# Score pair, transposed pair and masks of layer 0's attention, in another order on TensorE

## The chip, the cores and the metric

The kernel runs on one core of a Trainium2 chip. The metric is device time in microseconds: 8930.07 us is the median of three runs of the kernel before (8908.9 to 8934.11).

## The reference

A network of two layers is applied to 32 sequences of 512 tokens with 256 features:

- `x = x + attn0(layernorm(x))`: q and k come partly from a small compressed projection and partly from a rotary one, both through a gelu; 16 heads of 16 columns; scores `q k^T / 4` with a **causal mask** (a query sees only keys at or before it); softmax; times v; output projection.
- `x = x + ffn0(layernorm(x))`: a router, four experts, simple experts and a short convolution along the tokens.
- `x = x + attn1(layernorm(x))`: ordinary attention with 16 heads, **without a mask**.
- `x = x + ffn1(layernorm(x))`: activations against 2048 patterns, averaged over the sequence, then top-k selections on whole sequences.

## The kernel before

One loop of 34 **turns** does everything up to the averages of the last layer; a short tail does the top-k selections. A turn works on up to three sequences at once, each at another depth, so that PE, ACT and DVE always have something of another layer to do. What every engine does in a turn is one list, `ORDER`, written out by `order()`: 64 **steps**, k = 0 to 63, and between them the rest of the layers (`REST`: projections, layernorms, experts, `fills` for the patterns) by weights that spread it. Each engine walks the list in order and waits on semaphores where another one's result is needed; PE never passes an item.

A step has two items that always stand side by side:

- **t**, the transposed scores for the softmax, `("t", layer, half, group, key tile, pair)`: for a pair of heads, keys on the partitions, queries along the columns. ACT takes the exponential (L655) into `probs`, and `pv` (L1009) multiplies that with the values.
- **s**, the plain scores ten steps ahead, `("s", layer, half, pair, query tile)`: queries on the partitions. DVE takes the maximum of each row (L828). The maxima of eight such items are turned on PE (`m`), copied by ACT and sent by a DMA on SP's queue into two more rows of `q_stack`, so that t's matmul subtracts them.

Both are pairs of matmuls: side 0 works with partitions from 0 on, side 1 with partitions from 64 on, each on its own PSUM bank. Steps 0 to 31 of a turn are layer 0 for t, and steps 54 to 63 and 0 to 21 are layer 0 for s.

In layer 0 the scores are causal. Only the needed columns are made: t has 512, 384, 256 or 128 columns for key tile 0, 1, 2, 3, and s has 128, 256, 384 or 512 for query tile 0, 1, 2, 3. On the diagonal block of 128 columns a mask is then added by a matmul of a bfloat16 identity with a bfloat16 mask over all 128 partitions, one for each side: `mask_k` for t (L1082), `mask_q` for s (L1064). The last mask's end tells the reader (`ring_filled`) that the pair is there.

Four of PSUM's banks serve these items (`RING_BANKS["att"]`): two for t and two for s. So t of a step waits until ACT has read t of the step before, and s waits until DVE has read s of the step before (`wait_free`). PE's order in a layer 0 step is: wait, t pair, two masks, wait, s pair, two masks. In layer 1 it is: wait, t pair, wait, s pair.

In what follows t(k), s(k) and their masks are those of step k; `turn 10` is the one that begins at 2494.4 us. Other names: `n`, `y`, `o` are the turns and the projection that end an attention, `turn` transposes normed tokens, `fills` are two f32 products of 512 columns for ACT's gelu, `load` and `store_qk` move q and k through DRAM on SP's queue.

Of the kernel before, what the change touches and what calls it, by code (L numbers as in the profile page):

```python
# [14 lines left out]
P = 128  # L15
B, S, E = 32, 512, 256
# [14 lines left out]
SIDE = P // 2  # L31
PARTS = 3 * HD
# [113 lines left out]
ORDER = order()  # L146
# [110 lines left out]
def build_layers(nc, top, sem, acts_sum, ident, x, wpack, wff, cpack, rpack, rope, out):  # L257

    with ExitStack() as ctx:
# [10 lines left out]
        identb = sb("identb", [P, P], BF16)  # L270
        mask_q = sb("mask_q", [P, P], BF16)
# [113 lines left out]
        o_bank = ctx.enter_context(nc.psum_tensor("o_bank", [P, S], F32))  # L385

        ring_filled = sem("ring_filled")
        stack_free = sem("stack_free")
        behind_cleared = sem("behind_cleared")
        behind_stored = sem("behind_stored")  # L390

# [53 lines left out]
        def pair(use):  # L445
            return ring[:, PLACE[use]:PLACE[use] + 2, :]

        def wait_for(eng, sig, b, n):
            eng.wait_ge(sig.sem, sig.after(b, n))

        def wait_free(pe, b, *uses):

            for who in READ_BY:
                turns = [before(use)[who] for use in uses if who in before(use)]
                if turns:
                    turn, rank = max(turns)
                    wait_for(pe, ring_read[who], b, turn * ring_read[who].per + rank + 1)
# [59 lines left out]
        @block.sync  # L517
        def _(sp):
            with sp.Fori(0, TURNS) as b:
                def store_qk(layer, hf, k):  # L520

                    n = 2 * (1 - layer) + hf
                    sp.dma_start(qk_dram[layer, hf, 2 * k:2 * k + 2].rearrange("k p t -> p k t"),
                                 qk[:, 2 * k:2 * k + 2, :].bitcast(F32)).then_inc((q_stored, k_stored)[k].sem, SEM_DMA)

                for here, (kind, *i) in enumerate(ORDER):
                    if kind == "qk":
                        hf, k = i
                        wait_read(sp, b, ("qk", hf, k))
                        store_qk(1, hf, k)  # L530
                    elif kind == "split":
                        hf, k = i
                        wait_for(sp, qk_lo_made, b, 2 * hf + k + 1)
                        if (hf, k) == (0, 0):

                            wait_for(sp, stacked[1], b, 12)
                        store_qk(0, hf, k)
                    elif kind == "load":
                        layer, hf = i
                        last = (1 - layer, "t", hf, 1, TT - 1, 1)  # L540
                        n = 0 if (layer, hf) == (0, 1) else 2 * (1 - layer) + hf + 1
                        wait_full(sp, b, last, turn_of(last, here))
                        sp.sem_inc(stack_free, 1)
                        wait_for(sp, q_stored, b, n)
                        for blk, part in enumerate((0, 0, 1)):
                            for side in range(2):
                                r0 = side * SIDE + blk * HD
                                sp.dma_start(q_stack[r0:r0 + HD, hf, :, :].bitcast(F32),
                                             qk_dram[layer, hf, part].rearrange("(r p c) t -> p c r t", p=2, c=HD)[side])\
                                    .then_inc(stacked[hf].sem, SEM_DMA)  # L550
                        wait_for(sp, k_stored, b, n)
                        for blk, part in enumerate((2, 3, 2)):
                            for side in range(2):
                                r0 = side * SIDE + blk * HD
                                sp.dma_start(k_stack[r0:r0 + HD, hf, :, :].bitcast(F32),
                                             qk_dram[layer, hf, part].rearrange("(r p c) t -> p c r t", p=2, c=HD)[side])\
                                    .then_inc(stacked[hf].sem, SEM_DMA)
                    elif kind == "m":
                        layer, hf, g = i
                        wait_read(sp, b, (layer, "m", hf, g))  # L560
                        for side in range(2):
                            r0 = side * SIDE + PARTS
                            sp.dma_start(q_stack[r0:r0 + 2, hf, 2 * g:2 * g + 2, :].bitcast(F32),
                                         max_rows_sb[4 * side:4 * side + 4, :].bitcast(F32)).then_inc(max_rows.sem, SEM_DMA)
                    elif kind == "out":
                        done = (b + B - BEHIND) % B
                        wait_read(sp, b, ("o", 1, 1))
                        sp.dma_start(rows_of_x(out[done]), x_in[:, :, :]).then_inc(x_stored.sem, SEM_DMA)
                    elif kind == "res":
                        wait_for(sp, biased, b, 1)  # L570
                        wait_for(sp, res_loaded, b, 0)
                        sp.dma_start(res_dram, xr[:, :, :]).then_inc(res_stored.sem, SEM_DMA)
                    elif kind == "x_load":
                        new = b % B
                        wait_for(sp, x_stored, b, 1)
                        wait_for(sp, xh_made, b, 2 * TT)
                        sp.dma_start(x_in[:, :, :], rows_of_x(x[new])).then_inc(x_loaded.sem, SEM_DMA)
                    elif kind == "xr_load":
                        now = (b + B - 1) % B
                        wait_for(sp, res_stored, b, 1)  # L580
                        sp.dma_start(xr[:, :, :], rows_of_x(x[now])).then_inc(xr_loaded.sem, SEM_DMA)
                    elif kind == "res_load":
                        wait_for(sp, xh_made, b, 3 * TT)
                        wait_for(sp, res_stored, b, 1)
                        sp.dma_start(x_in[:, :, :], res_dram).then_inc(res_loaded.sem, SEM_DMA)
            wait_for(sp, x_stored, TURNS, 0)
            wait_for(sp, xr_loaded, TURNS, 0)
            wait_for(sp, res_loaded, TURNS, 0)
            wait_for(sp, q_stored, TURNS, 0)
            wait_for(sp, k_stored, TURNS, 0)  # L590
            wait_for(sp, max_rows, TURNS, 0)
            for hf in range(2):
                wait_for(sp, stacked[hf], TURNS, 0)
# [442 lines left out]
        def _(pe):  # L1036
            with pe.Fori(0, TURNS) as b:
                def channels(use, at, width=P):
# [2 lines left out]
                    product(bank(use), [weight(at + cc * width, P) for cc in range(CC)],  # L1041
                            [xt(cc) for cc in range(CC)]).then_inc(ring_filled, 1)

                def from_comp(use, at):
                    wait_free(pe, b, use)
                    product(bank(use), [weight(at, P)], [(comp_hi[:, :], comp_lo[:, :])]).then_inc(ring_filled, 1)

                for here, item in enumerate(ORDER):
                    kind, *i = item
                    if kind == "s":  # L1050
                        layer, hf, pr, qt = i
                        causal = layer == 0
                        use = (layer, "s", hf, pr, qt)
                        keys = (qt + 1) * P if causal else S
                        if (pr, qt) == (0, 0):
                            wait_for(pe, stacked[hf], b, 24 if hf == layer else 12)
                        wait_free(pe, b, use)
                        for side in range(2):
                            r = slice(side * SIDE, side * SIDE + PARTS)
                            last = nc.tensor.matmul(pair(use)[:, side, 0:keys], q_stack[r, hf, pr, qt * P:(qt + 1) * P],  # L1060
                                                    k_stack[r, hf, pr, 0:keys], start=True, stop=not causal)
                        if causal:
                            for side in range(2):
                                last = nc.tensor.matmul(pair(use)[:, side, qt * P:keys], identb[:, :], mask_q[:, :],  # L1064
                                                        start=False, stop=True)
                        last.then_inc(ring_filled, 1)
                    elif kind == "t":
                        layer, hf, g, kt, jp = i
                        causal = layer == 0
# [6 lines left out]
                        for side in range(2):  # L1076
                            r = slice(side * SIDE, side * SIDE + SHIFTED)
                            last = nc.tensor.matmul(pair(use)[:, side, q0:S], k_stack[r, hf, pr, kt * P:(kt + 1) * P],  # L1078
                                                    q_stack[r, hf, pr, q0:S], start=True, stop=not causal)
                        if causal:  # L1080
                            for side in range(2):
                                last = nc.tensor.matmul(pair(use)[:, side, q0:q0 + P], identb[:, :], mask_k[:, :],  # L1082
                                                        start=False, stop=True)
# [31 lines left out]
                    elif kind == "o":  # L1115
                        layer, n = i
# [456 lines left out]
```

## Time and profile before

| | |
|---|---|
| median of three runs | 8930.07 us |
| profiled execution | 8910.7 us |
| its span, first to last instruction | 8908.9 us |
| PE busy | 7302.5 us, 82% |
| PE weight loads busy | 3710.9 us, 42% |
| DVE busy | 4927.3 us, 55% |
| ACT busy | 4300.2 us, 48% |
| mean granted TensorE clock | 0.827 |

How to read it: PE and PEld (its weight loads) are one queue; a weight load stands beside the matmul that uses it and overlaps others. Where an engine is idle, the page names what ended the idle time: another engine's instruction, a DMA, or "issue", when nothing that the profile shows was waited for. The granted clock has two levels, 1.0 (2.4 GHz) and 0.5 (1.2 GHz). In the timeline "x2" is a pair of instructions in one row: the first number is the start of the first in us from the span's start, the second is the time from there to the end of the last.

### The profile page before, as it was taken

The numbers are of one execution on the slowest core, as the hardware profiler recorded it, in microseconds if no ns is written. First come the engines' busy times: TensorE is split into PE (matmuls) and PEld (weight loads), VectorE is DVE, ScalarE is ACT, GpSimd is POOL, SyncE is SP. The second block draws the span as 40 slices with busy tenths as digits, with TensorE's granted clock in tenths as the row PEclk, the third lists the DMA queues.
The fourth block names the chain that finished last, engine by engine and source line by source line (L and its number), as shares of the span: only waits on it lengthen the run. The fifth ranks groups of instructions, "written<-read, shape, count | busy, mean of one in ns | idle before, by whom it ended". The sixth has DMA issues, their size and how long they took to land. (4 is left out here: it accounts for less than half of the span.)

```text
span 8908.9 us, 117527 instructions
## 1 busy us (share of the span) xinstructions
PE 7302.5 (82%) x37009; PEld 3710.9 (42%) x37009; DVE 4927.3 (55%) x8724; ACT 4300.2 (48%) x6027; POOL 1116.2 (13%) x876
## 2 busy tenths in 40 slices
PE   7888888888888888888888888888888888888711
PEld 3444444444444444444444444444444444444300
DVE  5555555555555555555555555555555555555578
ACT  3555455554555545555544555455555545554400
POOL 2011111111110111111111011111111111011100
PEclk8888888888888888888888888888889888887855
DMA  3222222222222222222222222222222222222212
GB/s 89 61 58 46 61 57 46 50 55 59 60 54 61 53 51 58 54 46 56 53 61 59 55 60 45 61 58 49 46 60 54 61 60 54 60 54 50 80 58 94
DMA packets 288895, 513.65 MB, mean 58 GB/s; under 512 B 35856, under 2 KB 91664, under 8 KB 287632
## 3 DMA queue, kind: packets, MB, share of 16 engines
q1 hardware_dynamic: 288144, 504.43, 25.5%
q8 instruction: 375, 6.14, 0.3%
q14 instruction: 376, 3.08, 0.1%
HBM read 303.22 MB, written 196.61 MB: 56 GB/s over the span
## 5 line engine op out<-in xcount | busy, mean ns | idle before, releaser
L828 DVE TENSOR_REDUCE neg_max<-ring 128x2 f32<-128x1024 f32 (+3 forms) x2176 | 2220.7, 1021 | 2432.8 <-PE ring L1064 1579.0
L655 ACT ACTIVATE probs<-ring 128x1024 f32<-128x1024 f32 (+3 forms) x2176 | 1876.3, 862 | 1920.5 <-PE ring L1078 996.8
L1078 PE MATMUL ring<-q_stack,k_stack 50*128 50x512 f32 (+3 forms) x4352 | 1112.0, 507 | 888.8 <-ACT probs L655 691.8
L1009 PE MATMUL o_bank<-probs,values 128*32 128x512 f32 (+3 forms) x8712 | 1234.5, 645 | 2.9 <-PEq L1197 2.9
L1032 PE MATMUL ring<-xt,wf 128*128 128x512 f32 x2240 | 1184.0, 677 | 0.7 <-ACT xt L1240 0.7
L1060 PE MATMUL ring<-k_stack,q_stack 48*128 48x512 f32 (+3 forms) x4352 | 1032.5, 471 | 179.5 <-DVE neg_max L828 170.3
L1078 PEld LDWEIGHTS ring<-q_stack,k_stack 50*128 50x128 f32 x4352 | 452.4, 204 | 1742.3 <-ACT probs L655 896.0
L607 POOL TENSOR_TENSOR rstd<-var_eps,half_neg 128x4 f32<-128x4 f32 x136 | 138.1, 1016 | 4913.1 <-DVE var_eps L883 4913.1
L1032 PEld LDWEIGHTS ring<-xt,wf 128*128 128x128 f32 x2240 | 466.9, 220 | 684.3 <-issue 567.7
L687 ACT ACT_TABLE_LOAD x272 | 349.0, 1283 | 757.2 <-PE ring L1032 757.2
L993 PE MATMUL ring<-xt_hi,wh 128*128 128x512 f32 x1224 | 604.0, 493 | 39.6 <-ACT probs L655 39.6
L1060 PEld LDWEIGHTS ring<-k_stack,q_stack 48*128 48x128 f32 x4352 | 462.2, 209 | 414.8 <-DVE neg_max L828 277.4
L655 ACT ACT_TABLE_LOAD x442 | 567.1, 1283 | 54.6 <-PEq L492 39.4
L993 PE MATMUL ring<-xt_lo,wh 128*128 128x512 f32 x1224 | 545.1, 445 | 0.0
L993 PE MATMUL ring<-xt_hi,wl 128*128 128x512 f32 x1224 | 539.3, 441 | 0.0
L623 POOL TENSOR_TENSOR full<-full,cols 128x512 f32<-128x512 f32 (+3 forms) x340 | 355.5, 1046 | 26.7
L993 PEld LDWEIGHTS ring<-xt_hi,wh 128*128 128x128 f32 x1224 | 261.6, 214 | 221.8 <-ACT probs L655 110.4
L1082 PE MATMUL ring<-mask_k,identb 128*128 128x128 bf16 x2176 | 353.8, 252 | 0.0
L1064 PE MATMUL ring<-mask_q,identb 128*128 128x128 bf16 x2176 | 342.9, 245 | 0.0
L671 ACT ACTIVATE max_rows_sb<-ring 8x512 fp32r<-8x512 f32 x272 | 159.0, 584 | 364.6 <-PE ring L1098 364.6
L639 POOL TENSOR_TENSOR moe<-moe 128x1024 f32<-128x1024 f32 x34 | 79.7, 2345 | 2015.3 <-ACT moe L725 2015.3
L687 ACT ACTIVATE ring<-ring 128x512 f32<-128x512 f32 x544 | 318.5, 586 | 4.3 <-PE ring L1032 1.3
(195 smaller groups left out, 9419.3 us busy)
## 6 DMA issues: line engine op xcount, KB each, us to landing
qk_dram<-qk SPq DMA_DIRECT2D x272, 512.0 KB, 2.8
q_stack<-qk_dram SPq DMA_DIRECT2D x816, 128.0 KB, 4.8
k_stack<-qk_dram SPq DMA_DIRECT2D x816, 128.0 KB, 7.2
out<-x_in SPq DMA_DIRECT2D x35, 512.0 KB, 2.9
res_dram<-xr SPq DMA_DIRECT2D x34, 512.0 KB, 3.5
x_in<-in_x SPq DMA_DIRECT2D x34, 512.0 KB, 3.5
xr<-in_x SPq DMA_DIRECT2D x34, 512.0 KB, 5.3
x_in<-res_dram SPq DMA_DIRECT2D x34, 512.0 KB, 3.2
```

The source lines that it names most:

```text
L623: nc.gpsimd.tensor_tensor(out_, in0, in1, how).then_inc(conv_step.sem, 1)
L655: nc.scalar.activation(probs[:, u % 2, 2 * jp:2 * jp + 2, q0:S], pair(use)[:, :, q0:S], ACT.Exp, scale=SCALE).then_inc(freed(use), 1)
L671: nc.scalar.activation(max_rows_sb[:, :], bank(use)[0:8, :], ACT.Copy).then_inc(freed(use), 1)
L687: nc.scalar.activation(bank(use), bank(use), ACT.Gelu, accum_out=acts_sum[:, use[1], bass.ds(b, 1)]).then_inc(freed(use), 1)
L828: nc.vector.tensor_reduce(neg_max[:, hf, g, qt, :, at], pair(use)[:, :, 0:keys], AX.X, ALU.max, negate=True).then_inc(freed(use), 1)
L993: last = nc.tensor.matmul(dst, l, r, start=n == 0, stop=n == len(terms) - 1)
L1009: last = nc.tensor.matmul(o_bank[32 * j:32 * j + 32, q0:S], values[:, layer, kt, h * VW:h * VW + 32], probs[:, u % 2, j, q0:S], start=kt = ...
L1032: last = nc.tensor.matmul(dst, wf[:, cc, n * P:(n + 1) * P], xt3[:, cc, :], start=cc == 0, stop=cc == CC - 1)
L1060: last = nc.tensor.matmul(pair(use)[:, side, 0:keys], q_stack[r, hf, pr, qt * P:(qt + 1) * P], k_stack[r, hf, pr, 0:keys], start=True, sto ...
L1064: last = nc.tensor.matmul(pair(use)[:, side, qt * P:keys], identb[:, :], mask_q[:, :], start=False, stop=True)
L1078: last = nc.tensor.matmul(pair(use)[:, side, q0:S], k_stack[r, hf, pr, kt * P:(kt + 1) * P], q_stack[r, hf, pr, q0:S], start=True, stop=no ...
L1082: last = nc.tensor.matmul(pair(use)[:, side, q0:q0 + P], identb[:, :], mask_k[:, :], start=False, stop=True)
```

## The change

PE's order in a step in which both t and s are of layer 0 becomes: wait for t's banks, t pair, wait for s's banks, s pair, two masks of t, two masks of s. These are steps 0 to 21 of each turn. In steps 22 to 31 (s of layer 1) and 54 to 63 (t of layer 1) the order stays. No instruction of PE is added or taken away. On SP an increment of a semaphore named `passed` that nobody waits for is put between two waits in five more places of a turn; the one that was there under the name `stack_free` stays.

```diff
                     elif kind == "split": (SP; the same line in "res", "x_load", "res_load")
...
+                            sp.sem_inc(passed, 1)
                             wait_for(sp, stacked[1], b, 12)
...
-                        sp.sem_inc(stack_free, 1)
+                        sp.sem_inc(passed, 1)
...
+                def scores(item):
+
+                    _, layer, hf, pr, qt = item
+                    causal = layer == 0
+                    use = (layer, "s", hf, pr, qt)
+                    keys = (qt + 1) * P if causal else S
+                    if (pr, qt) == (0, 0):
+                        wait_for(pe, stacked[hf], b, 24 if hf == layer else 12)
+                    wait_free(pe, b, use)
+                    for side in range(2):
+                        r = slice(side * SIDE, side * SIDE + PARTS)
+                        last = nc.tensor.matmul(pair(use)[:, side, 0:keys], q_stack[r, hf, pr, qt * P:(qt + 1) * P],
+                                                k_stack[r, hf, pr, 0:keys], start=True, stop=not causal)
+                    if not causal:
+                        last.then_inc(ring_filled, 1)
+
+                def mask_scores(item):
+
+                    _, layer, hf, pr, qt = item
+                    use = (layer, "s", hf, pr, qt)
+                    for side in range(2):
+                        last = nc.tensor.matmul(pair(use)[:, side, qt * P:(qt + 1) * P], identb[:, :], mask_q[:, :],
+                                                start=False, stop=True)
+                    last.then_inc(ring_filled, 1)
...
                     if kind == "s":
...
+                        joined = here and ORDER[here - 1][:2] == ("t", 0) and i[0] == 0
+                        if not joined:
+                            scores(item)
+                        if i[0] == 0:
+                            mask_scores(item)
                     elif kind == "t":
...
                         if causal:
+                            if ORDER[here + 1][:2] == ("s", 0):
+                                scores(ORDER[here + 1])
                             for side in range(2):
                                 last = nc.tensor.matmul(pair(use)[:, side, q0:q0 + P], identb[:, :], mask_k[:, :],
                                                         start=False, stop=True)
```

## Rows read from the trace of the kernel before

**Rows 1.** The page, engines: busy us (share of the span), instructions.

```profile
PE 7302.5 (82%) x37009; PEld 3710.9 (42%) x37009; DVE 4927.3 (55%) x8724; ACT 4300.2 (48%) x6027; POOL 1116.2 (13%) x876
```

**Rows 2.** The waits: engine, line, what ended them, us in total, times, longest.

```profile
PEld ring L1064 <- issue: 213.8, 748, 0.4
```

**Rows 3.** Busy time by stretch, steps 0 to 21 of two turns; clock behind POOL.

```profile
6185.00:6270.30 85.30, 77.50 (x396) 40.41 (x396) 38.03 (x86) 33.43 (x51) 7.71 (x5) 0.74 0.37 84
6673.50:6748.40 74.90, 66.72 (x396) 34.41 (x396) 37.66 (x86) 33.28 (x51) 7.73 (x5) 0.89 0.42 95
```

**Rows 4.** Timeline of PE, step 18 of turn 10, clock at 1.0.

```profile
2566.35 0.44 PE L1078 MATMUL ring<-q_stack,k_stack 50*128 50x384 f32 x2 [1.90 <-ACT probs L655]
2566.72 0.29 PE L1082 MATMUL ring<-mask_k,identb 128*128 128x128 bf16 x2
2566.94 0.33 PE L1060 MATMUL ring<-k_stack,q_stack 48*128 48x128 f32 x2
2567.20 0.28 PE L1064 MATMUL ring<-mask_q,identb 128*128 128x128 bf16 x2
```

**Rows 5.** Timeline, steps 57 and 58 of turn 10: s directly behind t.

```profile
2716.33 0.40 PE L1060 MATMUL ring<-k_stack,q_stack 48*128 48x512 f32 x2
2716.66 0.28 PE L1064 MATMUL ring<-mask_q,identb 128*128 128x128 bf16 x2
...
2718.35 0.50 PE L1078 MATMUL ring<-q_stack,k_stack 50*128 50x512 f32 x2
2718.46 0.19 PEld L1060 LDWEIGHTS ring<-k_stack,q_stack 48*128 48x128 f32 x2
2718.69 0.23 PE L1060 MATMUL ring<-k_stack,q_stack 48*128 48x128 f32 x2
...
2718.85 0.28 PE L1064 MATMUL ring<-mask_q,identb 128*128 128x128 bf16 x2
```

**Rows 6.** Timeline of PE, clock at 0.5: step 36 of turn 10, steps 1 and 2 of turn 14.

```profile
2633.56 0.79 PE L1078 MATMUL ring<-q_stack,k_stack 50*128 50x512 f32 x2
2634.15 0.63 PE L1060 MATMUL ring<-k_stack,q_stack 48*128 48x512 f32 x2
...
3482.06 0.79 PE L1078 MATMUL ring<-q_stack,k_stack 50*128 50x512 f32 x2
3482.79 0.40 PE L1082 MATMUL ring<-mask_k,identb 128*128 128x128 bf16 x2
3483.11 0.80 PE L1060 MATMUL ring<-k_stack,q_stack 48*128 48x512 f32 x2
3483.84 0.40 PE L1064 MATMUL ring<-mask_q,identb 128*128 128x128 bf16 x2
3484.30 0.69 PE L1078 MATMUL ring<-q_stack,k_stack 50*128 50x384 f32 x2
...
3485.55 0.47 PE L1060 MATMUL ring<-k_stack,q_stack 48*128 48x128 f32 x2 [0.24 <-DVE neg_max L828]
```

**Rows 7.** Timeline of PE, steps 13 and 14 of turn 10.

```profile
2545.66 0.38 PE L1078 MATMUL ring<-q_stack,k_stack 50*128 50x256 f32 x2
...
2546.95 0.33 PE L1078 MATMUL ring<-q_stack,k_stack 50*128 50x128 f32 x2
...
2548.23 0.44 PE L1060 MATMUL ring<-k_stack,q_stack 48*128 48x128 f32 x2 [0.73 <-DVE neg_max L828]
```

**Rows 8.** Timeline of PE, first matmuls of steps 8 and 22 of turn 10.

```profile
2523.77 0.50 PE L1078 MATMUL ring<-q_stack,k_stack 50*128 50x512 f32 x2 [1.53 <-DMA q_stack<-max_rows_sb]
...
2578.52 0.33 PE L1078 MATMUL ring<-q_stack,k_stack 50*128 50x128 f32 x2 [1.76 <-ACT probs L655]
```

**Rows 9.** Timeline, behind step 5 of turn 10: what `o` reads, and `o`.

```profile
2512.32 0.69 DVE L853 TENSOR_TENSOR xt_lo<-ring,xt_hi 128x512 fp32r<-128x512 f32 x1 [2.16 <-ACT xt_hi L675]
...
2513.31 0.56 PE L993 MATMUL ring<-wh,xt_hi 128*128 128x256 f32 x1
```

**Rows 10.** SP's increment on line 543: duration min/median/max in ns.

```profile
L543 SPq EVENT_SEMAPHORE  x136: 17/17/17, 39.3 to 8315.2; - x136
```

More of the change, by code:

```diff
@@ L387, in build_layers @@
         ring_filled = sem("ring_filled")
-        stack_free = sem("stack_free")
+        passed = sem("passed")
         behind_cleared = sem("behind_cleared")
@@ L570, in _ @@
                         wait_for(sp, biased, b, 1)
+                        sp.sem_inc(passed, 1)
                         wait_for(sp, res_loaded, b, 0)
@@ L575, in _ @@
                         wait_for(sp, x_stored, b, 1)
+                        sp.sem_inc(passed, 1)
                         wait_for(sp, xh_made, b, 2 * TT)
@@ L583, in _ @@
                         wait_for(sp, xh_made, b, 3 * TT)
+                        sp.sem_inc(passed, 1)
                         wait_for(sp, res_stored, b, 1)
@@ L1050, in _ @@
                     if kind == "s":
[L1051 to L1066, printed above, removed]
+                        joined = here and ORDER[here - 1][:2] == ("t", 0) and i[0] == 0
[3 more added lines that the diff above has]
+                            mask_scores(item)
                     elif kind == "t":
```

## The prediction

> **What bounds the kernel.** I read the page's engines first: PE is busy 82% of the span, DVE 55%, ACT 48% [rows 1]. A busy PE is not a PE at its peak, so next I read the waits by line: the weight load of s's mask waits for nothing that the profile shows, 748 times, 0.29 us each [rows 2], and 748 is 22 x 34: exactly the steps that the change touches. Then the timeline of such a step. At the clock's upper level in step 18, t (384 columns) starts at 0, its masks at 0.37, s at 0.59, s's masks at 0.85 [rows 4]: 0.85 us, most of it a chain of pairs that each wait for the one before to drain. Where s stands directly behind t, the weights of s are loaded 0.11 us behind the start of t, and s starts 0.34 us behind the start of a t of 512 columns, 0.16 us shorter than t's own 0.50 [rows 5]. So these steps are bound by PE's changes from one kind of matmul to another, and the turn by PE, but for a few places where t or s waits for ACT, DVE or a DMA [rows 4, 6, 7, 8]. Last I read the clock by stretch: steps 0 to 21 took 85.3 us at a mean clock of 0.74 in one turn, 74.9 us at 0.89 in another, with the same 396 matmuls [rows 3].
>
> **The change, one step.** No matmul goes; two changes of kind go, t's masks to s and one of the two pair-to-mask changes, and the two pairs of masks stand in one row.
>
> Clock at 1.0, before: t to its masks 0.37 for 384 columns; masks to s 0.22; s to its masks 0.26 for 128 columns [rows 4]. Directly behind t, s is at its masks after 0.16 (128 columns) and 0.33 (512) [rows 5], so 0.17 us for 384 columns, 0.055 to 0.06 for each 128, and 0.10 less than in step 18, because its weights are there already. By the same step t to its masks is 0.43, 0.37, 0.31, 0.26 for 512, 384, 256, 128 columns. After: t to s 0.34 for 512 columns. For fewer columns no row shows it: it can't be longer than 0.34, and by 0.055 less for each 128 columns it would be 0.28, 0.23, 0.17. I take 0.30 for all three, near the row, and keep both ends. The masks of s then start two matmuls behind t's: a pair of masks lasts 0.28 where one of its two lasts about 0.22, so one follows another after 0.065 and two after 0.13. For 512, 384, 256, 128 columns of t the step shrinks by (t to masks) + 0.22 + 0.10 - (t to s) - 0.13: **0.28, 0.26, 0.20, 0.15 us**. The width of s drops out.
>
> Clock at 0.5, before: 0.73 for t of 512 to its masks, 0.32 or 0.33 to s, 0.73 from s of 512 to its masks; after: t to s 0.59 [rows 6]. That 0.59 is 0.14 under 0.73, and at the upper level the same two distances differ by 0.09 and the gain of s by 0.10; so I take 0.14 for the gain of s here (ends 0.10 and 0.22). The width counts double, 0.11 for each 128 columns; t to s for fewer columns lies between 0.59 and 0.48, 0.37, 0.26, and I take 0.50. Two more masks cost 0.16. The step shrinks by **0.45, 0.43, 0.32, 0.21 us**.
>
> **Where it counts.** t is handed to ACT later, by 0.07 to 0.3 us at the upper level (0.34 + 0.16 to 0.33 against 0.43) and up to 0.45 at the lower one, and now also waits for what s waits for. Queued behind that wait on PE are both pairs of masks; ACT's exponential waits for them, and the next t for ACT. So I went through the 22 steps of a turn, in stretches that end where PE waits.
>
> Steps 0 to 7. Step 0 runs at the upper level in most turns: 0.33. Step 1: t(2) waits for ACT's exponential of t(1) without slack, 2.24 us behind t(1), and s(2) for DVE's maximum of s(1), 3.49 us behind [rows 6]. After: t(1)'s masks move from 0.73 to 0.59 + 0.59 = 1.18, so t(2) to 2.69; s(1)'s masks from 1.78 to 1.34, so s(2) could start at 3.05, but starts 0.48 behind t(2), at 3.17. It is 0.32 earlier, its masks gain 0.14 and lose 0.16: 0.30 for steps 1 and 2 together, not 0.9. Steps 3 and 4 at the lower level: 0.43 and 0.32. Step 5 would be 0.32, but `o` starts 0.30 us behind the end of DVE's `xt_lo` [rows 9], which does not move with step 5: 0.29. Step 6: 0.15. Step 7: nothing, since t(8) waits 1.53 us for a DMA whose chain starts on PE in step 6 [rows 8]. Sum 1.82.
>
> Steps 8 to 15. Step 8 falls from the upper level to the lower one: 0.36. Step 9: 0.40. Steps 10, 11, 12: 0.26, 0.26, 0.20. Steps 13 and 14: t(14) waits for ACT 1.29 us behind t(13), s(14) for DVE 2.57 us behind it, having idled 0.73 [rows 7]. After: t(13)'s masks 0.63 instead of 0.31, t(14) at 1.61; s(13)'s masks 0.76 instead of 0.31 + 0.22 + 0.43 = 0.96, so s(14) 0.20 earlier; its weights still come behind the wait, and t(14)'s masks now stand ahead of its own: 0.20 - 0.13 = 0.07 for both. Step 15: nothing, t(16) waits for a DMA as t(8) does. Sum 1.55.
>
> Steps 16 to 21. Step 16: 0.28. Step 17: nothing, t(18) waits 1.90 us for ACT [rows 4], which is behind the gelu of step 16's `fills` and a table load. Step 18: 0.26; 19 and 20 at the lower level: 0.43, 0.32. Step 21: nothing, t(22) waits 1.76 us for ACT in the same way [rows 8]. Sum 1.29.
>
> Together 4.66 us a turn, x 34 = **158 us**. With t to s at its short ends 0.56 us a turn more, at 0.34 and 0.59 as much less; with the gain of s at 0.10 or 0.22 at the lower level -0.2 or +0.4. That is 3.9 to 5.6 us a turn, 133 to 190 us. If the waits in which steps 7, 15, 17 and 21 are lost were not fixed, these would add 0.15 + 0.15 + 0.28 + 0.20 = 0.78 us, 27 us in all.
>
> SP: five more increments a turn, at 0.017 us each [rows 10] 0.085 us, ahead of `store_qk`, `res`, `x_load`, `res_load`, none of which a matmul waits for without slack; the maxima's DMAs behind them on SP wait for ACT longer than that. Nothing, at most 3 us if every increment counted.
>
> The profiled execution took 8910.7 us, its span 8908.9; it is 19 us under the median. 8911 - 158 = 8753 there, and about **8770** beside the median of 8930.
>
> **Rivals.** *The clock lifts.* The stretch of steps 0 to 21 mostly runs at 0.74 and in a few turns at 0.89, and is then 10.4 us shorter [rows 3]: the lower level that follows the wait at the turn's start lasts through steps 1 to 5, or does not. With PE's gaps in these steps shorter, more turns may go like the second row. For: two rows of the same work differ only by this, so it hangs on little. Against: after the change PE idles longer at t(2), t(8), t(18) and t(22). If some 30 turns changed over, 30 x 10.4 = 312 us more, less about 1 us a turn because the steps shrink less at the upper level: 8770 - 280 = 8490; with a third of the turns 8680.
>
> *The clock falls*, the side on which it is slower. Place: the same longer waits, in front of steps 2, 8, 18 and 22, each followed by matmuls. Price: work of x us at the upper level takes x more at the lower one. It decides from 4.66 us a turn, that is when 4.7 us of work more runs at the lower level in every turn. With 10 us: 8770 + 34 x 10 = 9110. For: after the 1.90 us wait ahead of t(18) the next steps do run at the lower level. Against: they do so already, and a wait grows by 0.15 to 0.45 only.
>
> *The weights of s are not loaded ahead.* The row of a direct s has t at 512 columns in layer 1 [rows 5]; in layer 0 t is narrower. If s waits for t to drain as the masks do, a step gains 0.43 + 0.22 - 0.43 - 0.13 = 0.09 at the upper level, 0.73 + 0.33 - 0.73 - 0.16 = 0.17 at the lower one: six and eight steps that count, 0.54 + 1.36, and 0.1 for steps 1 and 2: 2.0 us a turn, 68 us: 8862. The row's weight load, 0.11 us behind t's start, speaks against it. The Trainium skill, "TensorE: Matmul & The Clock Gate", section "The mechanism", says that weight loads overlap matmuls in flight only when their row groups differ, and s's rows are t's; by that rule this rival would be the case. The trace does not agree: side 0 of s loads while side 0 of t runs.
>
> *The gain goes into the waits.* ACT and DVE set the turn, and what PE saves comes back as longer waits: 8930. For: t waits for ACT in several places. Against: each such chain starts behind a matmul that itself moves. Half of it lost: 8850.
>
> **How the numbers follow.** Forecast, 8700 to 8830: 0.60. Clock lifts, 8490 to 8700: 0.18. No prefetch or gain half lost, 8830 to 8903: 0.13. All lost: 0.04. Clock falls, over 8957: 0.05. A measurement of this kernel can tell 0.3%, 27 us, from no change. Faster: 0.60 + 0.18 + 0.13 = 0.91, of which I give 0.02 to the other two for what I have not seen: 0.89; same 0.05; slower 0.06. The range leaves out about 0.1 on each side: 8590 to 8865.
>
> **What would show it.** Right: t to s 0.28 to 0.34 at the upper level, third mask 0.13 behind the first, s idle ahead of s(2) gone, waits at t(8), t(18), t(22) longer by 0.15 to 0.3, t(2) 0.45 later behind t(1), the same clock. Wrong: t to s like t to masks; a mean clock off 0.83 by over 0.01; s(14)'s wait passed on to t(15).

## The result, and the profile after

The kernel after takes 8553.92 us (median of four runs, 8540.58 to 8563.02), the kernel before beside it 8919.49 us (four runs, 8893.43 to 8934.11). The ratio is 0.9592 with the interval [0.9564, 0.962]: 366 us less, where 160 was forecast. The profiled execution took 8563.02 us, 348 us less than that of before, and its mean granted clock is 0.861 instead of 0.827.

The page after: its row of engines (busy us, share of the span, instructions), which stands against [rows 1], and of its DMA queues (packets, MB, share of 16 engines) one that is needed later:

```profile
PE 6808.2 (80%) x37009; PEld 3527.4 (41%) x37009; DVE 4917.3 (57%) x8724; ACT 4308.8 (50%) x6027; POOL 1116.7 (13%) x876
...
q14 instruction: 376, 3.08, 0.2%
```

The instructions are the same in number; DVE, ACT and POOL are busy as long as before to within 10 us, and PE 494 us less. So PE's own work got shorter, by more than the whole kernel did.

The timeline of PE after, one turn (it begins at 5447.60 us); "x2" rows as in [rows 4]. In this kernel t is L1096, s L1059, t's masks L1102, s's masks L1069, the exponential L659, the maximum L832.

```profile
5452.28 0.45 PE L1096 MATMUL ring<-q_stack,k_stack 50*128 50x384 f32 x2 [1.00 <-ACT probs L659]
5454.71 0.47 PE L1059 MATMUL ring<-k_stack,q_stack 48*128 48x128 f32 x2 [1.98 <-DVE neg_max L832]
...
5457.52 0.69 PE L1096 MATMUL ring<-q_stack,k_stack 50*128 50x384 f32 x2
5458.01 0.41 PE L1059 MATMUL ring<-k_stack,q_stack 48*128 48x256 f32 x2
5458.35 0.40 PE L1102 MATMUL ring<-mask_k,identb 128*128 128x128 bf16 x2
...
5471.83 0.50 PE L1096 MATMUL ring<-q_stack,k_stack 50*128 50x512 f32 x2 [1.74 <-DMA q_stack<-max_rows_sb]
...
5506.00 0.45 PE L1096 MATMUL ring<-q_stack,k_stack 50*128 50x384 f32 x2 [2.36 <-ACT probs L659]
5506.28 0.23 PE L1059 MATMUL ring<-k_stack,q_stack 48*128 48x128 f32 x2
5506.44 0.28 PE L1102 MATMUL ring<-mask_k,identb 128*128 128x128 bf16 x2
5506.56 0.28 PE L1069 MATMUL ring<-mask_q,identb 128*128 128x128 bf16 x2
...
5520.28 0.33 PE L1096 MATMUL ring<-q_stack,k_stack 50*128 50x128 f32 x2 [2.06 <-ACT probs L659]
```

The weight loads of step 18, on PEld:

```profile
5506.00 0.19 PEld L1096 LDWEIGHTS ring<-q_stack,k_stack 50*128 50x128 f32 x2 [2.53 <-ACT probs L659]
5506.11 0.19 PEld L1059 LDWEIGHTS ring<-k_stack,q_stack 48*128 48x128 f32 x2
```

Step 18 (5506.00) answers to [rows 4], with the same tile and the same clock: from t to s's masks 0.85 us before, 0.56 after. The weights of s are loaded 0.11 us behind the start of t, t to s is 0.28 for 384 columns, and the masks of s stand 0.12 behind t's. Step 3 (5457.52) is a step at the lower level. The waits that were to grow did, in the median of 33 turns: t(18) from 2.06 to 2.35 (the 1.90 of [rows 4] is the shortest of the 33), t(8) from 1.53 to 1.75, t(22) from 1.76 to 2.06 us.

The waits after (what waited, what ended it, us in total, times, longest); the masks of s stood with 213.8 us and 748 times in [rows 2]:

```profile
PE ring L1096 <- ACT probs L659: 786.6, 615, 2.7
PEld ring L1102 <- issue: 203.7, 665, 0.7
PEld ring L1069 <- issue: 78.5, 272, 0.4
DVE xt_lo L857 <- issue: 60.1, 24, 4.1
```

and two rows of the same view before, which the prediction did not use:

```profile
PE ring L1078 <- ACT probs L655: 691.8, 513, 2.7
DVE xt_lo L853 <- issue: 32.4, 13, 3.5
```

t waits 95 us more for ACT, and PE still ends 348 us sooner. Of the masks, s's now wait only in the steps whose order stays, and t's 665 times, against 639 times and 181.4 us before. The last row of each fence is a wait of DVE that grew; it comes back below.

Busy time by stretch, before: first 33 whole turns, then steps 0 to 7, 8 to 21 and 22 to 63 of one turn of middling length. Columns: stretch, its us, busy us (instructions) of PE, PEld, DVE, ACT, POOL, granted clock, share of the DMA engines, GB/s.

```profile
39.60:8133.20 8093.60, 6961.11 (x35575) 3544.76 (x35575) 4378.37 (x8118) 4152.16 (x5808) 1058.24 (x825) 0.84 0.26 55
6185.10:6213.90 28.80, 26.68 (x144) 14.47 (x144) 15.84 (x36) 10.15 (x15) 3.36 (x2) 0.64 0.30 46
6213.90:6270.40 56.50, 50.83 (x254) 25.95 (x254) 22.29 (x52) 23.27 (x35) 4.35 (x3) 0.79 0.41 103
6270.40:6430.60 160.20, 133.94 (x682) 67.42 (x682) 94.36 (x160) 92.40 (x126) 24.42 (x20) 0.89 0.21 39
```

The same of the kernel after:

```profile
39.40:7795.20 7755.80, 6480.10 (x35574) 3365.57 (x35574) 4368.56 (x8118) 4160.55 (x5808) 1058.84 (x825) 0.88 0.27 58
5447.60:5471.80 24.20, 18.84 (x144) 11.04 (x144) 15.91 (x36) 10.27 (x15) 3.37 (x2) 0.86 0.40 58
5471.80:5520.30 48.50, 41.23 (x254) 22.63 (x254) 22.19 (x52) 23.35 (x35) 4.35 (x3) 0.89 0.43 120
5520.30:5683.10 162.80, 135.69 (x682) 68.08 (x682) 94.65 (x160) 92.39 (x126) 24.31 (x20) 0.88 0.21 39
```

All of the gain lies in the 22 changed steps, and there the clock moved: in these two turns from 0.64 to 0.86 and from 0.79 to 0.89, over 33 turns from 0.67 to 0.80 and from 0.80 to 0.89. Steps 22 to 63 gave nothing.

For all kernels of the study the same by stretch, mean of 33 turns, worked out from the starts of t in the traces; in brackets the part of it in which the granted clock was at its lower level (us):

| kernel | steps 0-2 | 3-7 | 8-15 | 16-21 | 22-63 | turn |
|---|---|---|---|---|---|---|
| before | 10.3 (8.4) | 18.4 (10.7) | 28.6 (8.6) | 26.9 (13.4) | 161.0 (36.2) | 245.3 (77.4) |
| after | 10.5 (6.5) | 14.9 (3.6) | 25.4 (4.6) | 22.5 (6.2) | 161.6 (36.0) | 235.0 (56.9) |
| e1_first8 | 10.0 (6.1) | 15.1 (3.8) | 27.9 (8.1) | 27.0 (13.7) | 160.8 (35.4) | 240.9 (67.1) |
| e2_last14 | 10.5 (8.1) | 17.5 (8.0) | 25.1 (4.4) | 22.7 (6.9) | 161.1 (35.2) | 236.9 (62.7) |
| e3_warm_old | 9.1 (1.7) | 17.3 (8.0) | 26.7 (5.7) | 21.4 (1.3) | 159.8 (28.1) | 234.2 (44.8) |
| e4_warm_new | 9.6 (3.2) | 14.9 (3.2) | 23.8 (0.6) | 20.0 (0.0) | 159.9 (28.3) | 228.2 (35.4) |
| e5_drained | 10.8 (8.1) | 18.6 (11.6) | 28.5 (8.1) | 27.0 (13.8) | 159.4 (31.3) | 244.3 (72.9) |
| e6_half_masks | 9.7 (7.7) | 15.6 (6.3) | 24.7 (4.6) | 22.9 (8.1) | 157.8 (32.8) | 230.7 (59.6) |
| e7_join32 | 10.4 (8.3) | 15.1 (3.7) | 25.4 (5.0) | 22.6 (6.7) | 158.0 (28.8) | 231.5 (52.6) |
| e9_increments | 10.0 (7.2) | 17.9 (9.6) | 28.2 (7.9) | 26.8 (13.3) | 160.6 (34.6) | 243.5 (72.6) |
| e10_full_masks | 9.9 (9.0) | 15.8 (6.6) | 24.8 (5.4) | 23.3 (8.7) | 159.0 (35.3) | 232.8 (65.0) |
| e11_full_masks_warm | 9.1 (3.1) | 15.9 (6.9) | 23.0 (0.9) | 19.5 (0.1) | 157.2 (26.3) | 224.7 (37.2) |
| e12_join32_warm | 9.8 (3.7) | 14.9 (3.6) | 23.6 (0.5) | 20.0 (0.0) | 159.5 (29.7) | 228.0 (37.5) |

Each row is one execution. PE's order is the same in before and e9_increments, so their difference, 1.8 us a turn and 4.8 at the lower level, is about what two executions of one order can differ by.

### The profile page after: what moved, and what is told of

Read it like the earlier page. It is cut to its first block and busy times, and to the rows that moved or that the text cites. A ratio compares the mean times of both kernels' runs of the same rounds, so it can differ in the third digit from the quotient of the medians.

```text
span 8561.2 us, 117629 instructions
## 1 busy us (share of the span) xinstructions
PE 6808.2 (80%) x37009; PEld 3527.4 (41%) x37009; DVE 4917.3 (57%) x8724; ACT 4308.8 (50%) x6027; POOL 1116.7 (13%) x876
## 5 line engine op out<-in xcount | busy, mean ns | idle before, releaser
L832 DVE TENSOR_REDUCE neg_max<-ring 128x2 f32<-128x1024 f32 (+3 forms) x2176 | 2221.8, 1021 | 2218.0 <-PE ring L1069 1316.2
L659 ACT ACTIVATE probs<-ring 128x1024 f32<-128x1024 f32 (+3 forms) x2176 | 1877.5, 863 | 1888.3 <-PE ring L1096 973.7
L1096 PE MATMUL ring<-q_stack,k_stack 50*128 50x512 f32 (+3 forms) x4352 | 1075.6, 491 | 992.5 <-ACT probs L659 786.6
L1013 PE MATMUL o_bank<-probs,values 128*32 128x512 f32 (+3 forms) x8712 | 1217.3, 637 | 2.9 <-PEq L1217 2.9
L1096 PEld LDWEIGHTS ring<-q_stack,k_stack 50*128 50x128 f32 x4352 | 438.5, 198 | 1834.5 <-ACT probs L659 1022.4
L1036 PE MATMUL ring<-xt,wf 128*128 128x512 f32 x2240 | 1115.7, 644 | 0.7 <-ACT xt L1260 0.7
L1059 PE MATMUL ring<-k_stack,q_stack 48*128 48x512 f32 (+3 forms) x4352 | 932.5, 424 | 201.3 <-DVE neg_max L832 192.2
L1036 PEld LDWEIGHTS ring<-xt,wf 128*128 128x128 f32 x2240 | 441.8, 208 | 638.9 <-issue 486.8
L997 PE MATMUL ring<-xt_hi,wh 128*128 128x512 f32 x1224 | 583.1, 476 | 40.1 <-ACT probs L659 40.1
L1059 PEld LDWEIGHTS ring<-k_stack,q_stack 48*128 48x128 f32 x4352 | 455.7, 206 | 344.5 <-DVE neg_max L832 300.1
L627 POOL TENSOR_TENSOR full<-full,cols 128x512 f32<-128x512 f32 (+3 forms) x340 | 354.6, 1043 | 26.7
L1102 PE MATMUL ring<-mask_k,identb 128*128 128x128 bf16 x2176 | 341.0, 244 | 0.0
L1069 PE MATMUL ring<-mask_q,identb 128*128 128x128 bf16 x2176 | 329.2, 237 | 0.0
L675 ACT ACTIVATE max_rows_sb<-ring 8x512 fp32r<-8x512 f32 x272 | 159.0, 585 | 333.1 <-PE ring L1118 333.1
```

The source lines that it names most:

```text
L627: nc.gpsimd.tensor_tensor(out_, in0, in1, how).then_inc(conv_step.sem, 1)
L659: nc.scalar.activation(probs[:, u % 2, 2 * jp:2 * jp + 2, q0:S], pair(use)[:, :, q0:S], ACT.Exp, scale=SCALE).then_inc(freed(use), 1)
L832: nc.vector.tensor_reduce(neg_max[:, hf, g, qt, :, at], pair(use)[:, :, 0:keys], AX.X, ALU.max, negate=True).then_inc(freed(use), 1)
L997: last = nc.tensor.matmul(dst, l, r, start=n == 0, stop=n == len(terms) - 1)
L1013: last = nc.tensor.matmul(o_bank[32 * j:32 * j + 32, q0:S], values[:, layer, kt, h * VW:h * VW + 32], probs[:, u % 2, j, q0:S], start=kt = ...
L1036: last = nc.tensor.matmul(dst, wf[:, cc, n * P:(n + 1) * P], xt3[:, cc, :], start=cc == 0, stop=cc == CC - 1)
```

## The experiments

Ratios are to the kernel before, run beside each on the same chip. The question after the result: is the gain the order of PE's work, the clock, or something else that the change touches?

**One part of the change alone.** e1_first8 keeps the new order in steps 0 to 7 only, e2_last14 in steps 8 to 21 only; e9_increments has SP's increments and PE's old order. There are four of them a turn, not five: in the trace of the kernel after, lines 536, 572, 578 and 587 have one each, 34 times.

```diff
 e1_first8 (in e2_last14: >= 8)
-joined = here and ORDER[here - 1][:2] == ("t", 0) and i[0] == 0
+joined = here and ORDER[here - 1][:2] == ("t", 0) and i[0] == 0 and step_at(here - 1) < 8
...
-if ORDER[here + 1][:2] == ("s", 0):
+if ORDER[here + 1][:2] == ("s", 0) and step_at(here) < 8:
```

> The new order in steps 0 to 7 of a turn alone, the old one in steps 8 to 21. Theory 1 (the order saves 0.29 us a step at the upper clock and 0.44 at the lower one, and the rest of the gain is TensorE's clock, which rises in the very stretch in which the order changed, since its drains are gone): steps 0 to 7 as in the changed kernel, 25.4 us a turn with 10 us at the lower level (before 28.7 with 19); steps 8 to 21 as before, 55.5 us with 22 at the lower level. 34 x 3.3 = 112 us off, ratio 0.987. Theory 2 (the clock's gain comes from the turn's new length, which puts its waits elsewhere against the clock's own rhythm, wherever the length is saved): the lower level loses time in steps 8 to 21 too, by over 5 us a turn, or loses none in steps 0 to 7; ratio under 0.98 or over 0.992. Theory 3 (the order alone gives all, the clock only looks different): steps 0 to 7 shrink by 3.3 us with the time at the lower level unchanged at 19.

> The new order in steps 8 to 21 alone, the old one in steps 0 to 7. Theory 1: steps 0 to 7 as before, 28.7 us a turn with 19 at the lower level; steps 8 to 21 as in the changed kernel, 47.9 us (before 55.5) with 11 at the lower level (before 22); 34 x (7.6 - 0.6) = 238 us off, ratio 0.973. With e1_first8 it adds up to the whole change, 0.959. Theory 2: the time at the lower level falls in steps 0 to 7 as well, by over 4 us a turn. Theory 3: no change of the time at the lower level.

> The kernel before with SP's five more increments a turn alone. All theories: the same, ratio 0.997 to 1.003; they cost at most 3 us. If they cost or save more, SP's queue has a part in the result.

Measured: e1_first8 8758.86 us, 0.983 [0.9804, 0.9855]; e2_last14 8625.18 us, 0.9679 [0.9654, 0.9705]; e9_increments 8909.0 us, 0.9991 [0.9959, 1.0023]. Both parts gain more than was expected (0.987 and 0.973), and they add up to 0.049 against 0.041 for the whole; no run explains the excess. The table shows each in its own steps: e1 has steps 3 to 7 of after and steps 8 to 21 of before, e2 nearly the reverse. The lower clock goes with them, as theory 1 had it: 9.9 us in steps 0 to 7 of e1, 11.3 in steps 8 to 21 of e2. The 16.1 us that e2 has in its unchanged steps 0 to 7 are under the 19.1 of before, but e9 has 16.8 there. So the rise of the clock belongs to the steps whose order changed and is not carried over from one place of the turn to all others. The increments cost nothing that can be measured.

**The clock alone.** e3_warm_old has the old order, and PE fills waits of the turn with matmuls that nobody reads: 10, 5, 3, 7 and 6 of 512 columns ahead of the waits of t(0), t(8), t(16), t(18) and t(22), into a bank that is free. e4_warm_new is the same with the new order.

```diff
+if (here, kind) in WARM_AT:
+    spare, n = WARM_AT[here, kind]
+    wait_free(pe, b, spare)
+    for _ in range(n):
+        nc.tensor.matmul(bank(spare), wh[:, 0:P], wh[:, 0:S], start=True, stop=True)
```

> The kernel before, with 10, 5, 3, 7 and 6 extra matmuls of 512 columns (into a free bank that is overwritten later) ahead of the waits of t(0), t(8), t(16), t(18) and t(22); at the upper clock they take 0.215 us each, less than the waits that they fill. It asks what the clock alone is worth in the old order. Theory 1: the time at the lower level in steps 0 to 21 falls from 41 us a turn to under 20, and the turn shrinks by half of what goes away, 8 to 11 us: 270 to 370 us off, ratio 0.96 to 0.97, with no step's distance between t and its masks changed at a given level. Theory 3: the clock may rise but the time stays, ratio 0.99 to 1.01. If the lower level stays (the waits are not what brings it), the ratio is 1.00 and the question goes on.

> The changed kernel with the same extra matmuls. Theory 1: the lower level in steps 0 to 21 falls from 21 us a turn to under 10, 3 to 5 us a turn less than the changed kernel: ratio to the kernel before 0.94 to 0.95; against e3_warm_old it shows the order alone at the upper clock: some 15 steps on the path x 0.29 = 4.3 us a turn, 150 us, 0.017 of the time. Theory 3: the difference to e3_warm_old is as large as between the two kernels without the extra matmuls, 0.041.

Measured: e3_warm_old 8553.8 us, 0.9623 [0.9575, 0.967]; e4_warm_new 8352.52 us, 0.938 [0.9356, 0.9405]. The 33 turns of e3:

```profile
43.50:7771.90 7728.40, 6742.49 (x36600) 3521.37 (x36599) 4369.64 (x8118) 4150.86 (x5808) 1060.45 (x825) 0.90 0.27 58
```

With 31 matmuls a turn more than before, and the old ones in their old order, the turns take 365 us less, the clock at 0.90 instead of 0.84. In this kernel a higher clock alone is worth about as much as the whole change. e3 is where theory 1 put it; e4 is just below its range, and its distance to e3, 0.024, lies between theory 1's 0.017 and theory 3's 0.041, because the clock still rose with the order: the lower level in steps 0 to 21 falls from 16.7 to 7.0 us a turn. What the order is worth with the clock out of the way is seen in steps 16 to 21, where e3 is nearly and e4 wholly at the upper level: taken in the turns in which both are, 20.81 and 20.04 us. The 0.77 us are three steps that count (16, 18 and 20), at 0.29 to 0.30 each, less 0.12 that step 19 loses because t(20) now waits 0.35 us for ACT.

**The drains put back.** A drain is here what a change of kind costs over a step to the same kind: t of 384 columns to its masks was 0.37 us [rows 4], to s it is 0.28. e5_drained is the kernel after with one matmul of a single column over all 128 partitions between t and s; both pairs of masks still stand in one row.

```diff
 def scores(item, drained=False):
...
     wait_free(pe, b, use)
+    if drained:
+        nc.tensor.matmul(pair(use)[:, 0, 0:1], identb[:, :], mask_q[:, 0:1], start=True, stop=True)
     for side in range(2):
```

> The changed kernel with one more matmul in each joined step: one column over all 128 partitions, between the t pair and the s pair (into s's bank, which s then overwrites). Masks stay in one row behind both pairs; only the direct step from t to s is undone. Theory 1 (the saving is the change from half-array pairs to the full-array mask and back, which drains the array, and the clock rises because these drains are gone): t to the column 0.43 us (512 columns, upper clock), s 0.15 to 0.2 behind it, its weights not loaded ahead; a step is as long as before or 0.05 us longer, the time at the lower level in steps 0 to 21 is back at 38 to 45 us a turn, and since ACT is still handed t later, the ratio to the kernel before is 1.00 to 1.015. Theory 4 (it is the four masks in one row that save and that raise the clock): ratio 0.985 or less, lower level under 30 us.

Measured: 8888.74 us, 0.9972 [0.9948, 0.9995]. The timeline of one of its steps at the upper level (t L1098, the column L1058, s L1061, masks L1104 and L1071):

```profile
6671.46 0.44 PE L1098 MATMUL ring<-q_stack,k_stack 50*128 50x384 f32 x2
6671.83 0.18 PE L1058 MATMUL ring<-mask_q,identb 128*128 128x1 bf16 x1
6671.94 0.33 PE L1061 MATMUL ring<-k_stack,q_stack 48*128 48x128 f32 x2
6672.19 0.28 PE L1104 MATMUL ring<-mask_k,identb 128*128 128x128 bf16 x2
6672.32 0.28 PE L1071 MATMUL ring<-mask_q,identb 128*128 128x128 bf16 x2
```

A column's worth of work, and t to s's masks is 0.86 us again, 0.30 more than after: the column starts 0.37 behind t, where the masks stood before [rows 4], and s 0.11 behind the column. The order is the new one, the time is the old one, and in the table so is the clock: 72.9 us a turn at the lower level against 77.4 before, 72.6 in e9 and 56.9 after. The expected loss of up to 0.015 from handing t to ACT later did not come. Both gains hang on the change of kind between pair and full matmul, not on where the masks stand.

**The drains taken out without the new order.** e6_half_masks has the old order, and each side's mask matmul goes over the 64 partitions of that side only; half of each mask is left out. e10_full_masks leaves nothing out: the 128 x 128 mask of a side is made of two matmuls of 64 partitions and 64 columns, with constants of another shape.

```diff
 e6_half_masks (mask_k likewise)
-identb[:, :], mask_q[:, :],
+identb[side * SIDE:side * SIDE + SIDE, :], mask_q[side * SIDE:side * SIDE + SIDE, :],
 e10_full_masks (mask_k likewise)
-for side in range(2):
-    last = nc.tensor.matmul(pair(use)[:, side, qt * P:keys], identb[:, :], mask_q[:, :],
...
+for part in range(2):
+    for side in range(2):
+        r, c0 = slice(side * SIDE, side * SIDE + SIDE), qt * P + part * SIDE
+        last = nc.tensor.matmul(pair(use)[:, side, c0:c0 + SIDE], stats4[r, 0 + part, :],
+                                mask_q[r, r], start=False, stop=bool(part))
```

> The kernel before, old order, but each mask's matmul uses only the 64 partitions of its side, the row groups of t's and s's own matmuls; so half of each mask is left out. Theory 5 (what costs is the change between half-array and full-array use, not the change of type): t to its masks 0.34 us instead of 0.43 at the upper clock for 512 columns, masks to s 0.12 or less instead of 0.22, s to its masks 0.10 shorter; 0.25 to 0.3 us a step, in the steps with masks on one side as well, and the clock rises: ratio 0.95 to 0.965 without any change of the order. Theory 6 (the change from fp32r to bfloat16 and back costs it): distances as before, ratio 0.995 to 1.005.

> The kernel before, old order, with whole masks that stay in the half array of their side: each 128 x 128 mask as two matmuls over 64 partitions and 64 columns, with constants set up once (the block that is masked throughout rides on a partition that the triangle does not need). Nothing is left out. Theory 5 (the change between half-array and full-array use costs, whatever the order): as with the half masks, 0.3 us a step or more at the upper clock, less what two more small matmuls and weight loads of a pair cost, up to 0.08 us for each of 64 pairs a turn; the clock rises as there: 231 to 236 us a turn, ratio 0.947 to 0.966. If the type of the masks or the number of matmuls decided, it would be slower than before.

Measured: e6_half_masks 8426.17 us, 0.9461 [0.9418, 0.9505]; e10_full_masks 8454.94 us, 0.9538 [0.9486, 0.959]; e6 is just under its expected range, e10 in it. The timeline of a step at the upper level in e6 (t, t's masks, s, s's masks):

```profile
3068.07 0.44 PE L1078 MATMUL ring<-q_stack,k_stack 50*128 50x384 f32 x2
3068.36 0.23 PE L1082 MATMUL ring<-mask_k,identb 64*128 64x128 bf16 x2
3068.40 0.31 PE L1060 MATMUL ring<-k_stack,q_stack 48*128 48x128 f32 x2
3068.54 0.23 PE L1064 MATMUL ring<-mask_q,identb 64*128 64x128 bf16 x2
```

and in e10:

```profile
3327.92 0.44 PE L1098 MATMUL ring<-q_stack,k_stack 50*128 50x384 f32 x2
3328.21 0.23 PE L1104 MATMUL ring<-mask_k,mask_rows 64*128 64x64 bf16 x4
3328.28 0.31 PE L1078 MATMUL ring<-k_stack,q_stack 48*128 48x128 f32 x2
3328.42 0.23 PE L1084 MATMUL ring<-mask_q,mask_rows 64*128 64x64 bf16 x4
```

The masks are still bfloat16 between f32 pairs, and still after each pair, but t to s's masks is 0.47 and 0.50 us instead of 0.85. So it is not the type that makes PE wait, nor the order, but the change between matmuls on half of the partitions and matmuls on all of them. The Trainium skill, "TensorEngine Tiling (Array Packing)", section "Key Properties", says that a change of the tiling mode, unlike a change of the tile within a mode, drains TensorE. These rows agree. The price here: with the three changes between t and s's masks taken out, a step is 0.35 to 0.38 us shorter at the upper level. Inside e10's steps no such change is left, and with PE's old order it is level with the kernel after or a little ahead (0.9538 against 0.9592, and the intervals overlap), in spite of 128 matmuls a turn more.

**More of the same.** e7_join32 has the new order in steps 22 to 31 too, where s belongs to layer 1 and has no mask; there the end of t's masks now tells both readers. e11_full_masks_warm is e10 with the matmuls of e3 in the waits, e12_join32_warm is e7 with them.

```diff
 e7_join32
-joined = here and ORDER[here - 1][:2] == ("t", 0) and i[0] == 0
+joined = here and ORDER[here - 1][:2] == ("t", 0)
...
-if ORDER[here + 1][:2] == ("s", 0):
+if True:
```

> The changed kernel with the s pair directly behind the t pair in steps 22 to 31 too, where s is of layer 1 and has no mask: t, s, two masks of t. Theory 1: there too a change of kind goes, 0.2 to 0.3 us in steps 22 to 25, 27, 29 and 31, nothing or a little lost in 26, 28 and 30 because t of the next step waits for ACT; the lower level in steps 22 to 31 falls by some us from 15.8 us a turn: ratio to the kernel before 0.945 to 0.956. Rival (ACT is handed t 0.07 to 0.45 us later where PE waits for ACT in every second step, and that takes all): ratio 0.958 to 0.967.

> The same with the extra matmuls of 512 columns ahead of five waits. The clock's part and the order's part are separate, so the lower level in steps 0 to 21 falls to under 10 us a turn and the turn by 4 to 7 us more: ratio to the kernel before 0.925 to 0.945.

> The changed order in steps 0 to 31 with the extra matmuls. By the sum of what both did alone (0.938 with the extra matmuls in the changed kernel, 0.946 against 0.959 for the ten more steps): ratio 0.922 to 0.932. If the two gain from the same thing, the clock in steps 22 to 31, it stays at 0.933 to 0.94.

Measured: e7_join32 8434.83 us, 0.9463 [0.942, 0.9506]; e11_full_masks_warm 8222.43 us, 0.9284 [0.923, 0.9338]; e12_join32_warm 8322.51 us, 0.9394 [0.9344, 0.9445]. e7 gains on the kernel after, as expected, in steps 22 to 63, where the lower level falls from 36.0 to 28.8 us a turn; but beside the filled waits the ten joined steps give nothing more: e12 is where e4 is (0.938), the second of the two ways that were expected. e11 is the fastest kernel of the study, and beats both; its ratio was expected, though 11.0 us a turn in steps 0 to 21 stay at the lower level where under 10 were.

## Why the prediction was wrong

The sign and the mechanism on PE were right; the time fell outside the range because the forecast took the clock to stay the same. The rows put the gain of 10.3 us a turn together so (steps as in the table, order's part from the measured saving of a step in the place where it counts):

| | measured | order | rest |
|---|---|---|---|
| steps 0 to 2 | +0.2 | -0.6 | +0.8 |
| 3 to 7 | -3.5 | -1.4 | -2.1 |
| 8 to 15 | -3.2 | -1.9 | -1.3 |
| 16 to 21 | -4.4 | -1.5 | -2.9 |
| 22 to 63 | +0.6 | 0 | +0.6 |

- **The step t to s.** Taken at 0.30 for the narrower t; over all turns it is 0.34, 0.28, 0.22, 0.16 us for 512, 384, 256, 128 columns at the upper level and 0.59, 0.49, 0.38, 0.27 at the lower one: the short ends. The weights are loaded ahead, and the rival *not loaded ahead* is out. The Trainium skill, "TensorE: Matmul & The Clock Gate", section "The mechanism", says that weight loads overlap matmuls in flight only when the row groups differ. The trace does not agree: t and s of a side have the same, and the load starts 0.11 us behind t all the same. The section also says that a load into the background weight buffer is pulled ahead of matmuls in flight; no run here shows whether this is one. The short ends were priced at 0.56 us a turn more; they are most of the 0.74 by which the order's part below, 5.4 us, exceeds the forecast 4.66.
- **The third mask.** 0.13 forecast, 0.122 measured (at the lower level 0.16 forecast, 0.188 measured). With it a step saves 0.29 (0.24 at 128 columns) and 0.44 us, against 0.15 to 0.28 and 0.21 to 0.45 forecast. Steps 10 to 12, always at the upper level, took 10.15 us and in most turns take 9.25: 0.90 for 0.72 forecast.
- **Steps 13 and 14.** 0.07 forecast, 0.18 measured (4.14 to 3.96): s(14) gained more. Its wait was not passed on to t(15).
- **Steps 7, 15, 17 and 21.** Nothing, as forecast: steps 15, 17 and 21 take the same 3.5, 3.4 and 3.0 us, and what the steps save stands in the waits at t(8), t(18) and t(22).
- **Steps 1 and 2.** 0.30 us gain forecast, 0.63 with step 0; measured for steps 0 to 2 a loss of 0.2. t(2) comes 2.07 us behind t(1) in most turns, not 0.45 later than 2.24, since step 1 now often runs at the upper level; where it stays at the lower one it is 2.66, near the 2.69 of the forecast. The idle time ahead of s(2) is not gone, it is 1.98 us in the turn shown. DVE comes late to the maximum of s(1), because `xt_lo`, which stands ahead of it, waits: 60.1 us in 24 turns, against 32.4 in 13. Nothing that the views show ended these waits. The transfers do show a pattern: of the eleven packets a turn on queue 14, which the page lists as kind "instruction", about two land in the turn's first 6 us, and in 28 of 33 turns after (25 before) `xt_lo` starts behind its data by over 0.3 us and 1.4 to 1.9 us behind the landing of such a packet, the median 1.8 in both kernels. In e3_warm_old, with the old order but a shorter turn, it is 32 of 33. The wait is thus likely one for DVE's code, which does not come sooner because PE does; no run changed it, so this is read, not shown.
- **Two misread rows.** That 748 is 22 x 34 [rows 2] is chance: 476 of these waits, 14 a turn, lie in steps 0 to 21; the other 272 lie in steps 55 to 63, whose order stays, and they are the 272 of 78.5 us left in the kernel after. And SP has four more increments a turn, 0.068 us, not five. Neither number entered the 158 us.
- **The same clock.** This is the step that failed: the mean granted clock went from 0.827 to 0.861. Its reason was that PE idles longer at t(2), t(8), t(18) and t(22). It does idle longer there, but t(8) and t(18) stand ahead of steps that now run at the upper level more often, not less. What the runs show on the other side are the drains, 0.3 us in each of 22 steps, that PE no longer spends. e5_drained puts them back and the lower level with them; e6 and e10 take them out in another way and the lower level goes down, to 59.6 and 65.0 us a turn; e3_warm_old shows what the clock is worth with the old order. Of the two rows on which the rival *clock lifts* stood [rows 3], most turns came near the second: the median clock of steps 0 to 21 went from 0.74 to 0.86.
- **Order and clock.** By the table of this section the order gave 5.4 us a turn, 184 us, and the rest in steps 3 to 21, which is put down to the clock, 6.3, 214 us; 1.4 us, 48 in all, were lost again in steps 0 to 2, where DVE's wait is, and in steps 22 to 63. The clock's part is what is left over and was not measured by itself; by e3_warm_old, where 32.6 us less at the lower level went with 11.1 us a turn, the 20.5 us less of the kernel after would be worth 7.0, an estimate. The split holds for the order priced at the old clock. Priced at the raised clock a step saves 0.29 and not 0.44, and more would be the clock's: the two multiply, and a sum of parts has no single answer.

The rival's price fits too: 8490 if some 30 turns changed over, 8680 with a third of them; 8554 lies between. In its place it was right only in part: it looked to steps 1 to 5, and of the 20.2 us a turn that left the lower level in steps 0 to 21, 11.2 left it in steps 8 to 21. Its chance, 0.18, was what was wrong, and with it the lower end of the range.

What stays open: what in the drains the chip answers to. The rows do not tell a drain from any other stretch in which PE streams nothing; e3 raised the clock with matmuls in waits and left every drain where it was. Nor do fewer drains by themselves mean less time at the lower level: in steps 0 to 21, e6 and e10 have no change of kind left inside a step, but 26.7 and 29.7 us a turn at the lower level, against 20.9 in the kernel after and 41.1 before.

## What to carry to other kernels

Where pairs of matmuls on half of the partitions alternate with matmuls on all of them, count the changes and not the matmuls: put equal kinds side by side, or cut the full one into halves so that no change is left. Before a forecast takes the clock as given, look for stretches of the same work at two clocks; if they are there, any edit on PE's idle time there, short or long, can move the clock, and that case needs a chance like the forecast's. An engine that is not the bound in the old trace can hold its own start of the turn: look at its unexplained waits before counting steps beside them.

## What the runs showed of the hardware that was not expected

- One matmul of a single column on all partitions between two pairs on halves costs 0.30 us, as much as the whole change of order saves in that step (e5_drained).
- Matmuls whose result nobody reads made the kernel faster: 31 of them a turn brought the ratio from 1 to 0.9623 with the old order and from 0.9538 to 0.9284 on top of e10_full_masks.
- The lower level is not tied to one cause: it went from 77.4 us a turn to 56.9 by the new order, to 44.8 by filling waits, to 35.4 by both.
